# A four-layer graph network: DVE's moments moved one block behind, and scaling and stores one block later in layers 2 and 3

## The diff under test

In layers 1 to 3 DVE's round b now does the products of block b, then the moments (`bn_aggr`) of block b - 1, then the statistics of block b. Reciprocal and negated mean are taken 2 blocks behind rather than 1. Layer 1's root chain for a pair is spread over two rounds: 4 operations in the even one, 9 in the odd one. APPLY_LAG and STORE_LAG of layers 2 and 3 go from 3 and 4 to 4 and 5. Layer 4 keeps its order.

```diff
-APPLY_LAG = [4, 3, 3, 4]
-STORE_LAG = [5, 4, 4, 5]
+APPLY_LAG = [4, 4, 4, 4]
+STORE_LAG = [5, 5, 5, 5]
...
-                    ka = (k - 2) % NRING if k % 2 == 0 else 0
+                    odd = k % 2
+                    ka = (k - 2 - odd) % NRING
...
-                    done = [0]
-                    rooted = l == 0 and k % 2 == 0 and within(b, 2, NBLK + 1)
+                    done = [QUAD if odd else 0]
+                    rooted = l == 0 and within(b, 2, NBLK + 2)
...
-                            if not rooted or i > ROOT_OPS:
+                            if not rooted or i > ROOT_OPS or i >= QUAD and not odd:
...
-                                dve.wait_ge(root_chain, (b - 2) * ROOT_OPS + 2 * i)
+                                dve.wait_ge(root_chain, (b - 2 - odd) * ROOT_OPS + 2 * i)
...
-                    late = 2 if l == 3 else 1
+                    late = 2
...
-                                root()
+                                if odd:
+                                    root()
...
-                            root(2 if j == BT - 1 else 1)
+                            if odd:
+                                root()
...
-                    if not within(b, 0, NBLK):
+                    if within(b, 0, NBLK):
+                        products()
+                    if within(b, 1, NBLK + 1):
+                        dve.wait_ge(stats_ready, node_count(l, b - 1))
+                        alone(dve, passed["dve"])
+                        moments(kk)
+                    if within(b, 0, NBLK):
+                        dve.wait_ge(y_stt, base + 2)
+                        dve.sem_inc(y_sum, 1)
+                        statistics(k)
+                    else:
                         root(ROOT_OPS + 1)
                         inverse()
                         negated_mean()
-                        return
-                    products()
-                    dve.wait_ge(y_stt, base + 2)
-                    dve.sem_inc(y_sum, 1)
-                    statistics(k)
-                    dve.wait_ge(stats_ready, node_count(l, b))
-                    alone(dve, passed["dve"])
-                    moments(k)
-
-                steps(dve, 0, NBLK + (2 if l == 3 else 1), NODE_STEADY, node_vectors, NRING)
+
+                steps(dve, 0, NBLK + 2, NODE_STEADY, node_vectors, NRING)
```

## The computation

```python
def _layernorm(x, axis=-1, eps=1e-05):
    m = jnp.mean(x, axis=axis, keepdims=True)
    v = jnp.var(x, axis=axis, keepdims=True)
    return (x - m) / jnp.sqrt(v + eps)
...
    x = _layernorm(x + _L0_gnn_ref(x, ...), axis=-1)
    x = _layernorm(x + _L1_gnn_ref(x, ...), axis=-1)
    x = _layernorm(x + _L2_gnn_ref(x, ...), axis=-1)
    x = _layernorm(x + _L3_gnn_ref(x, ...), axis=-1)
```

## Baseline

| What | Value |
|---|---|
| median of the runs | 3938.38 us |
| the profiled execution's own time, its span | 3938.39 us, 3936.4 us |
| PE, DVE, ACT, POOL busy over the span | 88%, 69%, 56%, 63% |
| 668 to 1052 us, node stage of layer 1: PE, DVE, ACT busy, DMA share | 249.35, 325.31, 242.00 us, 0.77 |
| 1642 to 1990 us, node stage of layer 2 | 320.34, 287.75, 254.96 us, 0.87 |
| 2465 to 2880 us, node stage of layer 3 | 386.05, 323.27, 289.01 us, 0.72 |
| 3430 to 3936 us, node stage of layer 4 | 402.38, 348.15, 370.96 us, 0.61 |
| DVE's idle time ahead of L1365 for PE, 1700 to 1900 us (60 blocks) | 4.5 us, 15 times |

### Its profile

The page is one execution under the profiler, slowest core; times in us unless marked ns, Lnnn a source line. Parts: engine busy times, 40 slices in busy tenths (PEclk is TensorE's granted clock), DMA queues, the critical chain, the costliest instruction groups (busy, mean ns, idle before and its releaser), DMA issues.

```text
span 3936.4 us, 103759 instructions
## 1 busy us (share of the span) xinstructions
PE 3466.3 (88%) x26652; PEld 3204.9 (81%) x26652; DVE 2717.4 (69%) x10500; ACT 2203.5 (56%) x6014; POOL 2490.0 (63%) x2969
## 2 busy tenths in 40 slices
PE   0799998666599999899989999899989999988886
PEld 0799997566499999877779999877779999977775
DVE  2577775888766666588856666588866666657776
ACT  0244443666534444477745555477756666657777
POOL 0377776888667777566667777400046666658887
PEclk9899999988899999999989999999989999999999
DMA  7822222777522222388932222288832222227775
GB/s 274 318 63 63 61 56 85 253 252 261 193 58 59 58 56 51 99 300 295 301 81 63 61 60 55 88 290 299 295 98 54 54 52 50 46 91 240 242 243 201
DMA packets 424017, 572.42 MB, mean 145 GB/s; under 512 B 218603, under 2 KB 242155, under 8 KB 419595
## 3 DMA queue, kind: packets, MB, share of 16 engines
q1 hardware_dynamic: 280746, 289.68, 25.0%
q0 software_dynamic: 81680, 114.98, 11.0%
q10 hardware_dynamic: 61488, 166.57, 10.8%
HBM read 356.40 MB, written 233.79 MB: 150 GB/s over the span
## 4 chain that ended last, share of the span: by engine, by line
PE 73%; DVE 9%; issue 6%; DMA 4%; ACT 4%; POOL 1%; ACTq 1%; DVEq 1%; SPq 1%; POOLq 0%
PE bank L764 17%; PE bank L797 12%; PE bank L807 5%; PE bank L873 5%; PE bank L876 4%; PE bank L754 3%; PE bank L820 3%; PE bank L817 3%; PE bank L771 3%; PE bank L812 3%; PE bank L885 3%; PE bank L789 3%; PE bank L846 3%; DVE stats L1372 2%; DVE arena L1365 2%
## 5 line engine op out<-in xcount | busy, mean ns | idle before, releaser
L551 POOL DMA_INDIRECT aggregates<-arena,meta x784 | 790.5, 1008 | 455.2 <-issue 253.8
L764 PE MATMUL bank<-same_all,msg 128*98 (+1 forms) x6272 | 755.5, 274 | 0.1
L538 POOL DMA_INDIRECT xg<-x_after,meta x588 | 585.5, 996 | 254.0 <-issue 246.6
L764 PEld LDWEIGHTS bank<-same_all,msg 128*98 128x98 f32 x6272 | 712.8, 166 | 0.8 <-issue 0.8
L1042 ACT ACTIVATE arena<-arena,shift,rstd 128x160 f32<-128x160 f32 x1500 | 658.5, 513 | 63.5 <-DVE shift L1307 60.8
L954 ACT ACTIVATE w<-bank 1x162 f32<-1x162 f32 (+1 forms) x784 | 257.9, 329 | 737.9 <-PE bank L797 730.7
L797 PE MATMUL bank<-w,arena 98*128 98x32 f32 (+1 forms) x4704 | 627.4, 270 | 0.0
L797 PEld LDWEIGHTS bank<-w,arena 98*128 98x128 f32 x4704 | 589.2, 192 | 0.0
L1372 DVE BATCH_NORM_STATS2 stats<-arena 128x6 f32<-128x160 f32 x1600 | 455.1, 314 | 43.2 <-DVE arena L1365 8.6
L1017 ACT ACTIVATE nT<-bank 128x640 f32<-128x640 f32 x400 | 281.9, 705 | 361.9 <-PE bank L876 183.2
L1260 DVE TENSOR_TENSOR arena<-bank,yv 128x192 f32<-128x192 f32 x294 | 105.2, 358 | 473.9 <-PE bank L817 289.2
(11 more groups left out here) (155 smaller groups left out, 7262.4 us busy)
## 6 DMA issues: line engine op xcount, KB each, us to landing
arena<-aggregates SPq DMA_DIRECT2D x400, 324.0 KB
x_after<-arena ACTq DMA_DIRECT2D x300, 320.0 KB, 3.6
arena<-x_after SPq DMA_DIRECT2D x300, 320.0 KB
aggregates<-arena ACTq DMA_DIRECT2D x25, 1296.0 KB, 11.4
arena<-nodes SPq DMA_DIRECT2D x100, 320.0 KB
out<-arena ACTq DMA_DIRECT2D x100, 320.0 KB, 4.0
same_all<-sorted_dst SPq DMA_DIRECT2D x7, 1792.0 KB, 8.2
aggregates<-arena,meta POOLq DMA_INDIRECT x784, 2.3
```

Source lines behind the costliest of these rows:

```text
L538: gp.indirect_dma_start(xg[:, k % XGR, 4 + t * F:4 + (t + 1) * F], None, xtab[l], at).then_inc(gathered[k], 16)
L551: gp.indirect_dma_start(agg, at, tot[:, kk % TRING, t, 0:AW], None, bounds_check=NP - 1, oob_is_err=False).then_inc(spread[kk], 16)
L764: last = nc.tensor.matmul(bank[5 + t][0:MR, c * P:(c + 1) * P], msg[:, k2, t, c, :], same_all[:, bass.ds(here[t], P)], start=True, stop=True)
```

## On the chip

The kernel now needs 3.4% more time.

The changed kernel takes 4070.29 us (median of 8 runs, 4065.11 to 4075.32) against 3938.24 us before (8 runs): a ratio of 1.0335, 95% interval 1.0323 to 1.0346. That is 132 us slower, 65 us beyond 4005 us, the top of the range.

A forecast was written before the change was run, and what follows sets the result against it. DVE was taken to set the pace in the node stages of layers 1 to 3, with PE close beside. From 3938 us, +38 for the later store in layers 2 and 3 and -10 for layer 1 gave 3966 us, range 3905 to 4005.

The forecast's parts named there:

- DVE sets the pace in layers 1 to 3, with PE beside it: Node stages of layers 1 to 3: DVE closely paces, PE beside it; a layer 2 block takes 3.31 us.
- Removing DVE's waits gives 43 us, of which 10 us a layer in layers 2 and 3 and 15 us in layer 1 count: DVE's wait between statistics and moments, 0.14 us a block over 300 blocks; credited 10 us each at most, layer 1 15.
- the other way: Layers 1 to 3: trips as short as 7.4 us, loads in time, DVE's removed waits count; 3905 us; faster 0.29.
- The later store closes the trip of a slot, 3.50 us a block, +38 us: Layers 2 and 3: slot's next load waits for the later store; (5.80 + 8.2) / 4 = 3.50 us a block, +38 us.
- the 8.2 estimated: Average trip of a slot, from its store through the next load until PE gets the rows: 8.2 us.
- the 5.80 us from the turning of a block to the next store: Layers 2 and 3: time from a block's turning to the store issued in the next round, read as 5.80 us.
- Layer 1 gains 10 us in sum: Layer 1: DVE's gain of 15 us, partly lost as later roots delay every second store, leaves -10 us.

## Looking back

### Why the prediction was wrong

The main cause of the measured 132 us: ACT was left waiting for results that DVE now delivers later. ACT's root waited 87.2 us for the moments against 8.6 us, the added part in layers 2 and 3 (86.1 against 7.6 us), and with that root alone moved one block later the kernel took 94.7 us less.

- **Layers 2 and 3, 101 us.** The moments went one block back, but ACT's root stayed 2 blocks behind, ahead of the scaling in ACT's round. ACT's waits for the moments rose from 8.6 to 87.2 us. With the root one block later in these two layers, and nothing else touched in the changed kernel, the waits were 2.0 us and the time fell from 4070.29 to 3975.55 us. The time lost is more than the added waits: the loop runs on through scaling, store, load and turning, and how the last 20 us or so divide over it was not measured apart.
- **Layer 1, 31 us.** The chain of small operations that makes scale and shift ended in the next round, after that block's products, moments and first statistic. ACT stood before its scaling, and its copy for PE came later. ACT's waits for the shift and the length of the node stage grew together: 60.8 and 403.7 us before; 63.3 and 405.4 us with the moments moved and the chain cut after 8 of its 13 operations; 77.9 and 420.2 us with the moments in their old place and a late chain; 92.2 and 434.9 us with the change, which cuts after 4. Moving the moments costs nothing here: with them moved, the chain cut after 8 and layers 2 and 3 as before, the kernel took 3942.28 us against 3940.86 us before.

The chains of waits of three kernels, each from 1750 to 1950 us in layer 2's node stage: before, with the change, and the changed kernel with the later root:

```profile
by line: PE bank L873 31.8%; PE bank L876 26.0%; PE bank L846 14.4%; PE bank L860 9.0%; PE bank L861 8.2%; PE bank L862 5.1%; issue 3.0%; DVE arena L1365 2.7%
```

```profile
by line: DMA x_after<-arena 30.4%; DMA arena<-x_after 17.5%; ACT arena L1042 12.6%; PE bank L873 7.2%; issue 7.1%; PE bank L876 6.5%; PE bank L846 4.8%; DVE arena L1366 2.9%; PE bank L860 2.3%; PE bank L861 2.0%; DVE mv L1385 2.0%; ACT std 
```

```profile
by line: ACT arena L1042 36.5%; ACT nT L1017 12.2%; issue 10.9%; ACTq L1013 8.7%; DMA x_after<-arena 6.9%; DMA arena<-x_after 6.4%; ACT std L1036 4.4%; PE bank L876 3.5%; PE bank L873 3.3%; PE bank L846 2.9%; PE bank L860 1.1%; PE bank L861
```

How a slot goes round, as means over 85 blocks of layer 3: from the turning of a block to the store issued in ACT's next round, and from that store to the turning of the block that takes the slot. The two add up, by construction, to 5 rounds before and to 4 with the later store:

| Kernel | turning to store | store to turning | sum by rounds |
|---|---|---|---|
| before | 5.83 us | 10.78 us | 16.61 / 5 = 3.32 us |
| changed | 6.75 us | 8.44 us | 15.19 / 4 = 3.80 us |
| changed, root one block later | 4.82 us | 8.48 us | 13.30 / 4 = 3.33 us |

Point by point:

- *DVE sets the pace in layers 1 to 3, with PE beside it.* This step failed in layers 2 and 3. There 94.5% of the chain before lies on PE (the first chain above), so time saved on DVE could not shorten the stage. ACT had no slack either: its round of store issue, copy, root and scaling takes 3.30 us with nothing from outside to wait for, as the changed kernel with the later root shows. In it DVE waited 36.0 us for PE in 200 us, and the stages were no shorter than before. The busy times hid ACT's part: from 1750 to 1950 us of the kernel before PE is busy 192.90 us, DVE 172.16 us and ACT only 152.75 us, as the issue of the store and the gaps around it are not in ACT's share. The Trainium skill, Perfetto Trace Analysis, § Identifying the Most-Contended Engine, takes the engine of highest occupancy as the most contended, with other measures for TensorE. Between DVE and ACT the trace of the kernel with the later root differs: DVE is busy 160.41 us and ACT 151.12 us in 200 us, yet ACT's lines hold 61.8% of the chain. In layer 1 DVE did set the pace before: of the chain from 700 to 1050 us its groups hold 60% or more, and most of the rest is time in which the profile shows no wait.
- *Removing DVE's waits gives 43 us, of which 10 us a layer in layers 2 and 3 and 15 us in layer 1 count.* The size was right (56.9 us of idle time became 15.0 us), its worth wasn't. Nothing arrived in the time: layer 1 without the late chain ran 405.4 us against 403.7, layers 2 and 3 with the later root 350.1 and 345.8 against 345.8 and 344.0. What held layer 1 once DVE was relieved stays open; its chain then spread over stores, loads, ACT, PE and POOL. The 3905 us named for the other way do not come out of these credits either: 3938 less 35 is 3903.
- *The later store closes the trip of a slot, 3.50 us a block, +38 us.* The measured term is +101 us. The trip itself was well sized: 8.44 us on average against the 8.2 estimated. The other part failed: the 5.80 us from the turning of a block to the next store were taken as fixed, and ACT's wait for the moments was put at nothing. With it they became 6.75 us, and (6.75 + 8.44) / 4 = 3.80 us is the block as measured, 3.81 us; 48% of layer 2's chain is then the stores and loads of the slots (the second chain above). Without it, in the changed kernel with the later root, they shrank to 4.82 us: about 1 us of the 5.80 was slack, and the block is 3.33 us, ACT's own round. So the later store by itself costs little. With the moments in their old place, the same late store and a root one block later, PE waited 80.0 us for rows and the kernel lost 5.6 us. PE's waits for rows rose as foreseen, from 38.4 to 95.4 us, but did not measure the loss.
- *Layer 1 gains 10 us in sum.* It lost 31. The prediction saw that the later chain delays every second store, but not that ACT, in order, then holds up its next copy and with it PE. With the change PE was idle 104.9 us ahead of L861 for ACT's copy; before, it was idle 100.8 us there for DVE. PE idled there only 4.1 us more than before: what changed is whom it waits for.
- *What the prediction never asked:* for each result that comes a round later, who waits for it, and was that reader moved too. Scaling and store were moved; the root was not.

On the issue of stores from ACT: the Trainium skill, DMA: Bandwidth & Descriptors, § Issuing engines are not separate DMA queues, says that issuing from another engine saves only the issuing sequencer's time, usually small beside the transfer. The trace agrees: an issue of 0.34 us is small beside a store of 3.2 to 3.8 us (medians). But 0.54 us from issue to copy is 16% of ACT's round of 3.30 us, and ACT has no room for it.

### What to carry to other kernels

When a result is moved one round back, list every reader on the in-order engines and move each by the same round; one left behind stalls all that stands after it. Before paying latency to relieve an engine, read which engine the chain of waits of that stage lies on, and add up the full round of each other engine from the timeline, start to start with its DMA issues, and not its busy share: a round with no room turns every new wait into time. When a long dependent chain is cut over two rounds, put the cut so that little of the second round's work stands before its end.

### What the runs showed that was not expected

- PE's wait for rows said little about the loss. Four kernels with the later store waited 89.2, 79.5, 80.0 and 95.4 us (38.4 us before) and lost about 26, 6, 7 and 101 us in layers 2 and 3: the later lags alone; the change with the later root; the later lags and root with the moments in their old place; and the change.
- In layer 1 the granted clock of PE fell with the change, from 0.90 to 0.84 of full speed between 680 and 1060 us, that is more of the time at the lower of its two levels (1.2 and 2.4 GHz), while PE waited more for ACT. With the chain cut at 8 and 5 it was 0.88. Over the whole stage PE's busy time for the same 1700 matmuls rose from 254.40 to 278.80 us. How much of the 31 us the clock adds was not tried apart. The rows speak for little: three kernels with the same layer 1 had clocks of 0.81, 0.83 and 0.84 and took 432.4, 432.2 and 434.9 us, and two with layer 1 as before had 0.88, not 0.90, and took 404.7 and 404.1 us against 403.7.
